# Four PSUM banks for the row maxima, three shared by scores and all other products, and 32-row output tiles for the value and output projections

**Profiler page.** How to read it: one execution, slowest core, us unless ns; L and a number is a source line. 1 busy time by engine, 2 the same in 40 slices (tenths; PEclk the granted TensorE clock), 3 DMA queues, 4 the chain that set the end, 5 groups by cost and what they waited for, 6 DMA issues and landing times. The chain is left out here.

```text
span 2326.0 us, 48689 instructions
## 1 busy us (share of the span) xinstructions
PE 2117.5 (91%) x14610; PEld 1160.1 (50%) x14610; DVE 1840.5 (79%) x4370; ACT 1544.5 (66%) x3153; POOL 1046.1 (45%) x1650
## 2 busy tenths in 40 slices
PE   6989999998999999999989999999888999999996
PEld 3333333333333333333333333333328999999996
DVE  6899989899899989899898999999954544445564
ACT  1677777777776777767676767777664666556553
POOL 3203444443434444444534445444344577645442
PEclk9999999999999999999999999999998999999997
DMA  4222223231323233231323332232233222222576
GB/s 123 47 41 57 57 56 69 42 71 35 68 47 65 49 67 61 49 74 35 68 39 64 55 63 58 56 59 43 61 118 112 72 71 82 89 65 70 155 241 184
DMA packets 135676, 170.79 MB, mean 73 GB/s; under 512 B 31568, under 2 KB 101592, under 8 KB 135414
## 3 DMA queue, kind: packets, MB, share of 16 engines
q1 hardware_dynamic: 118582, 134.25, 26.7%
q0 software_dynamic: 16896, 34.12, 4.2%
HBM read 64.86 MB, written 48.87 MB: 49 GB/s over the span
## 5 line engine op out<-in xcount | busy, mean ns | idle before, releaser
L978 DVE TENSOR_REDUCE sb_m_red<-banks 128x1 f32<-128x512 f32 x2048 | 1326.4, 678 | 154.6 <-PE banks L1491 153.1
L818 ACT ACTIVATE sb_arena_a<-banks 128x512 f32<-128x512 f32 x2048 | 1114.7, 599 | 444.3 <-PE banks L1515 421.2
L1491 PE MATMUL banks<-sb_arena_b 62*128 62x512 f32 x2048 | 815.2, 468 | 104.6 <-DVE sb_m_red L978 91.8
L1515 PE MATMUL banks<-sb_arena_b 64*128 64x512 f32 x2048 | 807.6, 463 | 7.1 <-ACT sb_arena_a L818 7.0
L1491 PEld LDWEIGHTS banks<-sb_arena_b 62*128 62x128 f32 x2048 | 347.6, 188 | 770.7 <-DVE sb_m_red L978 658.1
L1532 PE MATMUL banks<-sb_arena_a,sb_arena_d 128*32 128x512 f32 x4096 | 552.2, 611 | 6.5 <-ACT sb_arena_a L818 0.7
L747 POOL DMA_INDIRECT sorted_rows<-sb_rows,sb_place x256 | 251.4, 982 | 349.0 <-PE banks L1515 318.1
L791 POOL DMA_INDIRECT expert_out<-sb_arena_d x272 | 272.0, 1000 | 240.1 <-DVE sb_arena_d L1368 178.1
L1515 PEld LDWEIGHTS banks<-sb_arena_b 64*128 64x128 f32 x2048 | 338.4, 186 | 28.4 <-ACT sb_arena_a L818 28.0
L1657 PE MATMUL banks<-sb_arena_d,sb_arena_c 128*128 128x128 f32 x2176 | 290.8, 277 | 0.5 <-DVE sb_arena_c L1358 0.5
L1666 PE MATMUL banks<-sb_arena_c 128*128 128x128 f32 x2176 | 288.3, 276 | 0.0
(11 more groups left out here) (166 smaller groups left out, 1620.1 us busy)
## 6 DMA issues: line engine op xcount, KB each, us to landing
sb_arena_b<-sb_arena_c SPq DMA_DIRECT2D x768, 64.0 KB, 2.3
sb_arena_d<-sorted_rows SPq DMA_DIRECT2D x272, 66.0 KB
sb_x_in<-in_x_dram SPq DMA_DIRECT2D x16, 512.0 KB, 3.5
sb_res<-in_x_dram SPq DMA_DIRECT2D x16, 512.0 KB, 3.2
sb_x_all<-sb_res SPq DMA_DIRECT2D x16, 512.0 KB, 3.1
expert_out<-sb_arena_d POOLq DMA_INDIRECT x272
sorted_rows<-sb_rows,sb_place POOLq DMA_INDIRECT x256
sb_arena_a<-in_L_ffn_w_dram SPq DMA_DIRECT2D x4, 1024.0 KB, 7.1
```

Source lines behind the costliest of these rows:

```text
L818: nc.scalar.activation(probs[:, u % PRING, :], ps_score[:, u % RING, :], ACT.Exp, scale=SCALE).then_inc(exp_done, 1)
L978: nc.vector.tensor_reduce(out=m_red[:, s % 2, at:at + 1], in_=ps_max[:, m % SLOTS % RING, :], axis=AX.X, op=ALU.max).then_inc(max_taken, 1)
L1491: nc.tensor.matmul(ps_max[:, m % SLOTS % RING, :], qs[rows_of, g, l, half * HALF + t * P:half * HALF + (t + 1) * P], ks[rows_of, g, l, kh ...
L1515: nc.tensor.matmul(ps_score[:, u % RING, :], ks[rows_of, g, l, i * P:(i + 1) * P], qs[rows_of, g, l, half * HALF:(half + 1) * HALF], start ...
```

**Old kernel.**

| what | value |
|---|---|
| time, median of three runs | 2324.8 us |
| span of the profiled execution | 2326.0 us |
| TensorE (PE) busy | 2117.5 us, 91% |
| VectorE (DVE) busy | 1840.5 us, 79% |
| ScalarE (ACT) busy | 1544.5 us, 66% |
| row maxima on DVE (line 978), 2048 | 1326.4 us, 678 ns each |
| products for the maxima (line 1491), 2048 | 815.2 us, 468 ns each |
| products for the scores (line 1515), 2048 | 807.6 us, 463 ns each |
| exponentials on ACT (line 818), 2048 | 1114.7 us, 599 ns each |
| weighing (line 1532), 4096 records | 552.2 us, 611 ns each |

**Reference program.**

```python
# x: (16, 128, 32, 32), taken as 16 images of 128 channels x 1024 tokens; 8 heads of size 16
x = x + conv_ref(ln_c(x), Wq, Wk, Wv, Wproj, bproj)
#   q, k, v = einsum('btc,hcd->bhtd', xs, W)
#   att = softmax(q @ k^T / 4) over all 1024 keys;  out = att @ v;  out = out @ Wproj + bproj
t = to_tokens(x)                                  # (16, 1024, 128)
t = t + ffn_ref(ln_t(t), w_gating, w1, w2)
#   logits = t @ w_gating (16 experts), softmax, the top two experts of each token,
#   positions in an expert's queue by exclusive cumulative sums of the masks, capacity 256;
#   each expert: relu(rows @ w1) @ w2 (128 -> 512 -> 128); rows are combined by their gates
return from_tokens(t)
```

**Patch.** The banks are divided anew: four in a ring for the maxima, and three that the scores and every other product take in the order in which TensorE issues them. The value projection, the output projection and the gate logits are cut into tiles that write 32 rows each. The output projections move by one slot (13, 17 to 14, 18) and the value projections by about eleven (51, 54 to 62, 66); these four now stand in slots that have a weighing, behind it. ScalarE copies a product out in the same slot in which TensorE makes it, mostly one slot earlier than before. The gate logits are copied out by ScalarE, where VectorE used to read them from PSUM, and the first gate steps on VectorE are spread over three slots.

```diff
-RING = 3
+FRONT, MRING = 3, 4
-def ring_free(n):
-    return n - RING + 1 if n % SLOTS >= SLOTS % RING else n - SLOTS % RING + 1
+XT_AT, QK_AT, V_AT = (1, 5), (33, 41, 44, 48), (62, 66)
+OUT_AT, TOK_AT, LOGITS_AT, COUNT_AT, ROWS_AT = (14, 18), (20, 22), 36, 77, (74, 82)
+GATE_AT, CHOOSE_AT = 38, 44
+FRONT_BANK = {what: n % FRONT for n, what in enumerate(front_order())}
...
-        ps_score, ps_max = banks[:, 0:RING], banks[:, RING:2 * RING]
-        ps_pv, misc = banks[:, 6], banks[:, 7]
+        ps_max, ps_pv = banks[:, FRONT:FRONT + MRING], banks[:, FRONT + MRING]
+        def front(what, b, i=0):
+            return banks[:, 4] if b == B - 1 and what in LATE else banks[:, FRONT_BANK[what, b, i]]
...
+            def copy_logits(b):
+                wait(act, lg_psum, b + 1)
+                wait(act, route_a, ROUTE_A * b)
+                nc.scalar.activation(gat[:, :, :], front("logits", b)[:, 0:TB * E].rearrange("p (j e) -> p j e", j=TB),
+                                     ACT.Copy).then_inc(lg_taken, 1)
...
-            freed = [None]
-            def misc_free(sem_, value):
-                if freed[0] is not None:
-                    pe.wait_ge(*freed[0])
-                freed[0] = (sem_, value)
+            freed = [None] * 8
+            def take(bank, sem_, value):
+                if freed[bank] is not None:
+                    wait(pe, *freed[bank])
+                freed[bank] = (sem_, value)
...
             def project_v(b, half):
-                misc_free(v_copied, 2 * b + half + 1)
+                to = take_front("v", b, half, v_copied, 2 * b + half + 1)
                 for j in range(4):
-                    last = nc.tensor.matmul(misc[:, j * P:(j + 1) * P], xt[:, 4 * half + j, :], wv_sb[:, :, :],
-                                            start=True, stop=True)
+                    for q in range(0, P, 32):
+                        last = nc.tensor.matmul(to[q:q + 32, j * P:(j + 1) * P], xt[:, 4 * half + j, q:q + 32],
+                                                wv_sb[:, :, :], start=True, stop=True, skip_group_check=True)
...
-                wait(pe, max_taken, SLOTS * b + ring_free(m))
-                nc.tensor.matmul(ps_max[:, m % SLOTS % RING, :],
+                wait(pe, max_taken, SLOTS * b + m - MRING + 1)
+                nc.tensor.matmul(ps_max[:, m % MRING, :],
...
-                wait(pe, exp_done, SLOTS * b + ring_free(u))
-                nc.tensor.matmul(ps_score[:, u % RING, :], ks[rows_of, g, l, i * P:(i + 1) * P],
+                to = take_front("score", b, u, exp_done, SLOTS * b + u + 1)
+                nc.tensor.matmul(to, ks[rows_of, g, l, i * P:(i + 1) * P],
...
             def project_out(b, half):
-                misc_free(x1_ready, 2 * b + half + 1)
+                to = take_front("out", b, half, x1_ready, 2 * b + half + 1)
                 wait(pe, norm_steps, NORMS * (b + 1))
                 for j in range(4):
-                    last = nc.tensor.matmul(misc_of(b)[:, j * P:(j + 1) * P], att[:, (4 * half + j) * P:(4 * half + j + 1) * P],
-                                            wp_sb[:, :], start=True, stop=True)
+                    for q in range(P * (4 * half + j), P * (4 * half + j + 1), 32):
+                        last = nc.tensor.matmul(to[q % P:q % P + 32, j * P:(j + 1) * P], att[:, q:q + 32],
+                                                wp_sb[:, :], start=True, stop=True, skip_group_check=True)
```

More of the change, by code:

```diff
@@ L93, in wait_apart, with front_order @@
         eng.sem_inc(passed, 1)
-def ring_free(n):
-    return n - RING + 1 if n % SLOTS >= SLOTS % RING else n - SLOTS % RING + 1
+XT_AT, QK_AT, V_AT = (1, 5), (33, 41, 44, 48), (62, 66)
+OUT_AT, TOK_AT, LOGITS_AT, COUNT_AT, ROWS_AT = (14, 18), (20, 22), 36, 77, (74, 82)
+GATE_AT, CHOOSE_AT = 38, 44
+assert SLOTS % MRING == 0
+def front_order():
+    yield from (("xt", 0, 0), ("xt", 0, 1), ("wg", 0, 0))
+    yield from (("qk", 0, i) for i in range(4))
+    yield from (("v", 0, 0), ("v", 0, 1), ("m", 0, 0))
+    for b in range(B):
+        for u in range(SLOTS):
+            yield "score", b, u
+            if b < B - 1:
+                yield from (("xt", b + 1, i) for i, at in enumerate(XT_AT) if at == u)
+                yield from (("qk", b + 1, i) for i, at in enumerate(QK_AT) if at == u)
+                yield from (("v", b + 1, i) for i, at in enumerate(V_AT) if at == u)
+            if b > 0:
+                yield from (("out", b - 1, i) for i, at in enumerate(OUT_AT) if at == u)
+                yield from (("tok", b - 1, i) for i, at in enumerate(TOK_AT) if at == u)
+                if u == LOGITS_AT:
+                    yield "logits", b - 1, 0
+                if u == COUNT_AT:
+                    yield "counts", b - 1, 0
+            if u % UNITS == MSLOT and not (b == B - 1 and u > 96):
+                yield ("m", b, u // UNITS + 1) if u // UNITS + 1 < STAGES else ("m", b + 1, 0)
+LATE = ("out", "tok", "logits", "counts")
+FRONT_BANK = {what: n % FRONT for n, what in enumerate(front_order())}
 def norms_before(b, s):
@@ L300, in metaformer @@
         lg_taken = sem("lg_taken")
+        lg_scaled = sem("lg_scaled")
         gate_shifted = sem("gate_shifted")
@@ L817, in exp_unit @@
                     wait(act, pv_done, 32 * b + (u - PRING) // 4 + 1)
-                nc.scalar.activation(probs[:, u % PRING, :], ps_score[:, u % RING, :], ACT.Exp,
+                nc.scalar.activation(probs[:, u % PRING, :], front("score", b, u), ACT.Exp,
                                      scale=SCALE).then_inc(exp_done, 1)
@@ L824, in copy_xt @@
                 nc.scalar.activation(xt[:, 4 * half:4 * half + 4, :],
-                                     misc[:, :].rearrange("p (j c) -> p j c", j=4), ACT.Copy).then_inc(xt_copied, 1)
+                                     front("xt", b, half).rearrange("p (j c) -> p j c", j=4),
+                                     ACT.Copy).then_inc(xt_copied, 1)
             def copy_qk(b, i):
@@ L835, in copy_qk @@
                             wait(act, stacked[g][l], STACKED * b)
-                nc.scalar.activation(parts[:, o, 1, half * HALF:(half + 1) * HALF], misc[:, :],
+                nc.scalar.activation(parts[:, o, 1, half * HALF:(half + 1) * HALF], front("qk", b, i),
                                      ACT.Copy).then_inc(qk_copied, 1)
@@ L842, in copy_v @@
                 nc.scalar.activation(v_st[:, 4 * half:4 * half + 4, :, :].rearrange("p j h d -> p j (h d)"),
-                                     misc[:, :].rearrange("p (j n) -> p j n", j=4), ACT.Copy).then_inc(v_copied, 1)
+                                     front("v", b, half).rearrange("p (j n) -> p j n", j=4),
+                                     ACT.Copy).then_inc(v_copied, 1)
             def copy_m(b, s):
@@ L849, in copy_m @@
                 wait(act, m_loaded, 16 * SIDES * k)
-                nc.scalar.activation(m_row[0:MROWS, :], misc[0:MROWS, :], ACT.Copy).then_inc(m_copied, 1)
+                nc.scalar.activation(m_row[0:MROWS, :], front("m", *divmod(k, STAGES))[0:MROWS, :], ACT.Copy).then_inc(m_copied, 1)
             def copy_tokens(b, half):
@@ L855, in copy_tokens @@
                 nc.scalar.activation(tok[:, 4 * half:4 * half + 4, :],
-                                     misc_of(b)[:, :].rearrange("p (j c) -> p j c", j=4), ACT.Copy).then_inc(tok_copied, 1)
+                                     front("tok", b, half).rearrange("p (j c) -> p j c", j=4),
+                                     ACT.Copy).then_inc(tok_copied, 1)
+            def copy_logits(b):
[3 more added lines that the diff above has]
+                                     ACT.Copy).then_inc(lg_taken, 1)
             def gate_exponentials(b):
@@ L870, in copy_counts @@
                 wait(act, routed, b)
-                nc.scalar.activation(counts[:, :], misc_of(b)[:, 0:TB * 3 * E + 3 * E], ACT.Copy).then_inc(cs_taken, 1)
+                nc.scalar.activation(counts[:, :], front("counts", b)[:, 0:TB * 3 * E + 3 * E], ACT.Copy).then_inc(cs_taken, 1)
             copy_xt(0, 0)
@@ L884, in batch @@
                     if not last:
[L885 to L900, removed]
-                    if not first:
[L902 to L906, removed]
-                            gate_exponentials(b - 1)
[L908 to L912, removed]
+                        if u in XT_AT:
+                            copy_xt(b + 1, XT_AT.index(u))
+                        if u in QK_AT:
+                            copy_qk(b + 1, QK_AT.index(u))
+                        if u in V_AT:
+                            copy_v(b + 1, V_AT.index(u))
+                    if not first:
+                        if u in TOK_AT:
+                            copy_tokens(b - 1, TOK_AT.index(u))
+                        if u == LOGITS_AT:
+                            copy_logits(b - 1)
+                        if u == COUNT_AT:
+                            copy_counts(b - 1)
+                        if u == GATE_AT + 4:
```

(111 more changed lines are left out.)

18 lines of the change are left out of this document (8 added, 10 removed).

**Estimate beforehand.** No single engine limits attention: TensorE and VectorE hold each other up. With PE near 95.5 us, DVE 94.6 us and some coupling, images take 5 us less, 80 us over about 16, giving 2245 us, range 2200 to 2305 us.

**After the run.** The kernel now needs 3.1% less time.

The changed kernel took 2253.5 us (median of four runs, 2251.47 to 2254.34) against 2325.6 us before on the same chip. The ratio is 0.9687 with a 95% interval of 0.9674 to 0.9701: 3.1% faster, some 72 us.

A forecast was written before the change was run, and what follows sets the result against it.

The forecast's parts named there:

- TensorE and VectorE hold each other up, and one more bank loosens that: Attention part: a fourth maxima bank gives VectorE one more 678 ns reduction in hand; more than half of both engines' waits go.
- The wait for the single bank of the other products, 2 us an image, goes: Transposes of the maxima: their 2 us wait an image goes, since the product two places back has long been copied.
- The four projections save 1 to 1.5 us an image: Value and output projections, in a weighing's tile shape behind it, save a gap and a little streaming each, 1 to 1.5 us an image.
- The gap of 0.24 us: TensorE's gap before an output projection or a weighing; each of four projections right behind a weighing was to save one.
- An image takes 98.5 to 99 us: Attention part: with PE at about 95.5 us, DVE at 94.6 us and some coupling left, an image takes 5 us less.
- The rival: Attention part: 18 smaller products an image take score banks, PE waits 0.4 us each, 7 us an image; about 2355 us, slower chance 0.10.
- The expert part stays: The expert part, from about 1720 us on, was to stay unchanged.

**Why the prediction was right in its mechanism and off in its terms.**

The main cause of the 72 us is the fourth bank for the maxima. With it taken back alone the kernel took 2303.2 us, a ratio of 0.9883 to the kernel before where the change has 0.9687; by these ratios it is 46 us of the gain, give or take some 6 us. The 32-row tiles, above all those of the gate logits, give most of the rest: with all of them taken back the kernel took 2284.9 us, ratio 0.9813, which is 29 us lost. The two add up to 75 us, as much as the whole within the intervals of the ratios, so they hardly overlap, and the rest of the change (new slots, shared banks, earlier copies) brings nothing that these runs can tell, beyond the room that the sharing makes for the fourth bank.

- **TensorE and VectorE hold each other up, and one more bank loosens that.** Right, but the fourth bank alone does less for VectorE than was said. The prediction said that VectorE would have one more 678 ns reduction in hand while TensorE weighs or projects, and that more than half of both waits would go through it. By image VectorE's wait fell from 9.3 to 4.5 us, just over half, and TensorE's wait for VectorE from 5.5 to 1.7 us (63.7 and 20.0 us in 1200 us of trace). With three banks for the maxima and all else of the change kept they were 6.8 and 5.8 us. So the bank by itself took away most of TensorE's wait but a third of VectorE's (6.8 to 4.5 us); the rest of VectorE's fall came with the other parts of the change. Giving the bank to the scores and the other products instead brought 12 us rather than 46.
- **The wait for the single bank of the other products, 2 us an image, goes.** This step failed in its worth. The wait is gone, but waits at the shared banks came: in 1200 us of trace TensorE waits 8.2 us for a bank that the residual sum still reads, 6.0 us for an exponential and 5.3 us before the token transposes, together 1.6 us an image (the last of these is a data dependence that became visible, not a bank). A kernel with tiles and slots but the old single bank was as fast (ratio 0.9887) as the one with shared banks and three banks for maxima (0.9883). So removing this wait of TensorE brought nothing that the runs can tell. That it is because TensorE waits for VectorE instead is a reading and was not shown by itself.
- **The four projections save 1 to 1.5 us an image.** Mis-sized, and incomplete. With full products in the same slots a weighing and a projection took 2.08 us, with tiles 1.87 us, so four save about 0.85 us. The gap of 0.24 us that the place behind a weighing was to save was not saved: in slots of their own a full projection and a weighing took 1.09 and 1.00 us, as much as together, and one of the two value projections stood behind a weighing already in the kernel before. The prediction overlooked the gate logits, which the change also cuts into tiles: 1.89 us fell to 0.67 us an image. The sum, 2.1 us, was larger than the term, so that two errors partly made up for each other: too much hoped of the projections, nothing of the logits.
- **An image takes 98.5 to 99 us.** It takes 100.1 us. The base was 104 us in the prediction and 104.5 us by the residual sums; the fall was 4.5 us instead of 5, because TensorE and VectorE still cost each other 4.5 us of VectorE's wait. The prediction left 4 us over VectorE's 94.6 us, while 95.2 us of VectorE's work and 4.9 us beyond it were measured. About half a microsecond less gain in each of some 16 images is about the difference between the 2245 us foretold and the 2253.5 us measured.
- **The rival, that products in the scores' ring stall TensorE by 7 us an image.** It did not come to pass: the shared banks cost at most the 1.6 us named above. What the rival feared is real where the scores have two banks at all times: with four banks for the maxima, two for the scores and nothing shared, the kernel took 2459.8 us against 2326.0 before. In the changed kernel the ring is short by one only while a product stands in it.
- **The expert part stays.** Right: 581.5 us before and 582.1 us after from the last residual sum to the end.

What stays open: how the 29 us of the tiles divide. With the logits alone taken back 25 us went by the timed ratios and 16 us by the two profiled executions. By the traced durations it would be 1.22 us an image for the logits and 0.85 for the four projections.

**What to carry to other kernels.**

Where two in-order engines feed each other through a ring of buffers and both are 91 to 92% busy, try a further buffer first in the ring whose consumer is the busier one; here (VectorE is busier than ScalarE) that was worth 46 us, and 12 us in the other ring. Take it from a buffer that is used now and then, by letting the occasional users join a ring, and not from a ring that is always full: cutting the scores from three banks to two cost 134 us, though the maxima had a fourth bank for it. Small products with few moving columns deserve a look at their weight loads: cutting eight full products into tiles of 32 weight columns (the 32 rows that each writes) made the gate logits 2.8 times shorter.

**What the runs showed of the hardware that was not expected.**

Weight loads into separate 32-column tiles ran at the same time. The gate logits have 16 moving columns, and their weight loads fill the time of the products: 16 loads of 128x128 took 1.86 us, one every 116 ns, and 64 loads of 128x32, the same data, took 0.64 us, one every 10 ns. The durations of single loads (ns, shortest, median, longest), before and after:

```profile
L1556 PEld LDWEIGHTS banks<-sb_wg_c,sb_res x192: 186/192/193, 300.5 to 1464.0; 128*128 128x128 f32 x192
```
```profile
L1598 PEld LDWEIGHTS banks<-sb_wg_c,sb_res x768: 106/109/113, 388.3 to 1497.6; 128*32 128x32 f32 x192
```

The full loads overlap too, 192 ns long and 116 ns apart. At their pace a load of a quarter of the width would follow every 29 ns, an estimate (116 / 4); the tiled loads came about three times as fast. The Trainium skill, page "TensorEngine Tiling (Array Packing)", section "Key Properties", says that different tiles can load weights and multiply in parallel. The trace agrees: a single such load lasts 109 ns, and 64 of them are through in 0.64 us. With 128 moving columns the same tiling saved only 0.1 us in a projection (0.99 against 1.09 us).

A gate step on VectorE became twice as long on average without being changed, before and after (busy us, mean ns):

```profile
L1097 DVE TENSOR_TENSOR sb_tmp<-sb_tmp,sb_e_rev 128x128 f32<-128x128 f32 x24 | 6.7, 278 | 0.0
```
```profile
L1131 DVE TENSOR_TENSOR sb_tmp<-sb_tmp,sb_e_rev 128x128 f32<-128x128 f32 x24 | 13.6, 568 | 0.0
```

One of its two instructions an image lasts 0.85 us, the other 0.28. The timeline of the kernel after shows GpSimd at work on the next image's queries and keys during the long one, and not during the short one:

```profile
1005.58 1.28 POOL L650 TENSOR_TENSOR sb_arena_c<-sb_arena_c 128x512 fp32r<-128x512 f32 x1
```
```profile
1006.15 0.85 DVE L1131 TENSOR_TENSOR sb_tmp<-sb_tmp,sb_e_rev 128x128 f32<-128x128 f32 x1
...
1014.89 0.28 DVE L1131 TENSOR_TENSOR sb_tmp<-sb_tmp,sb_e_rev 128x128 f32<-128x128 f32 x1
```

The longer VectorE step, which reads two inputs from SBUF, ends at 1007.00 us, 0.14 us after the GpSimd one (1006.86), instead of after 0.28 us. The Trainium skill, page "GPSIMD Engine Reference", section "Specifications", says that GpSimd shares its SBUF interfaces with VectorE and contends with VectorE instructions that have two SBUF inputs; this pair agrees with it. It costs 2 x (568 - 278) ns = 0.6 us an image in this group, and the gate step before it (line 1127) grew from 278 to 492 ns. With the 32-row tiles and new slots of the projections alone, on the banks of before, the step took 274 ns; with three banks for the maxima in the changed kernel it took 563 ns. So the two came together with the shared banks and the slots that go with them, and not with the tiles. Whether the slots of ScalarE's copies or those of the gate steps did it was not tried.
